# One block for the first attention and the projections, with the own rows turned ahead of the last octet

### What does this kernel compute?

```python
wh = (x @ weight).reshape(n, 8, 64)
e = leaky_relu(awh_i[:, None, :] + awh_j[None, :, :], 0.2) + ((1.0 - adj) * -1e10)[:, :, None]
x1 = layernorm(x + einsum('ijh,jhf->ihf', softmax(e, axis=1), wh))
q, k, v = (einsum('nd,hdk->hnk', x1, W) for W in (Wqs, Wks, Wvs))
scores = einsum('hqk,hmk->hqm', q, k) / 8 + 0.01 * eye - 1e16 * (1.0 - max(adj, eye))
out = layernorm(x1 + einsum('hqm,hmk,hko->qo', softmax(scores), v, Wo))
```

### Which lines change?

The two blocks become one, with no meeting of the engines between them. The own rows are turned in front of the last octet instead of after it; x and Q weights are halved there, in buffers (`k.ring`) that lie over ring slots of the octets. The first group multiplies into a bank of `k.low`, the next three wait for the last unit's evacuation. Group 0 takes its halves in the order of the other groups. The divisors of chunk 1 are computed in the first attention. For chunk 1 VectorE divides and adds, where GpSimd did it tile by tile, and its statistics, root and scale come one group earlier (ScalarE's norm too). V weights load first, then x of chunk 1, K weights and the sums of chunk 1. From chunk 1 on the next chunk's rows are turned after groups 5 and 6, not 4 and 5.

```diff
@@ gat, scalar, after the octets
+            act.wait_ge(own_w_in, 16)
+            act.wait_ge(multiplied, U * OCTS - RING + 1)
+            for kb in range(KB):
+                nc.scalar.activation(k.wh_first[:, kb, :], k.own_w[:, kb].rearrange("p h f -> p (h f)"), ACT.Copy,
+                                     scale=WSCALE).then_inc(k.w_high, 1)
+            for t in range(TC):
+                act.wait_ge(own_normed, TC + t + 1)
+                nc.scalar.copy(k.xTh_first[:, :, t * P:(t + 1) * P], own_turned(t)).then_inc(k.t_high, 1)
@@ gat, vector
+                if u == 6 * H + 3 and j == 1:
+                    near_divisors(1)
...
             dve.wait_ge(den_made, U - 1)
+            for kb in range(KB):
+                dve.wait_ge(k.w_high, kb + 1)
+                nc.vector.scalar_tensor_tensor(out=k.wl_first[:, kb, :], in0=k.own_w[:, kb].rearrange("p h f -> p (h f)"), scalar=WSCALE,
+                                               in1=k.wh_first[:, kb, :], op0=ALU.mult, op1=ALU.subtract).then_inc(k.w_low, 1)
+            for t in range(TC):
+                dve.wait_ge(k.t_high, t + 1)
+                rows = slice(t * P, (t + 1) * P)
+                nc.vector.tensor_tensor(k.xTl_first[:, :, rows], own_turned(t), k.xTh_first[:, :, rows], ALU.subtract).then_inc(k.t_low, 1)
             for half in range(2):
                 evacuate(U - 1, half)
@@ gat, tensor
+                if n == U * OCTS - 1:
+
+                    pe.wait_ge(own_normed, TC)
+                    pe.wait_ge(evac, 2 * (U - 1))
+                    for own in range(TC):
+                        for kb in range(KB):
+                            mm = pe.transpose(k.low[:, own, kb * P:(kb + 1) * P], k.own_x1[:, own, kb * P:(kb + 1) * P], k.identf[:])
+                        mm.then_inc(own_normed, 1)
                 pe.wait_ge(neg_made, n + 1)
...
-            pe.wait_ge(own_normed, TC)
-            pe.wait_ge(evac, 2 * (U - 1))
-            for t in range(TC):
-                for kb in range(KB):
-                    pe.transpose(k.low[:, t, kb * P:(kb + 1) * P], k.own_x1[:, t, kb * P:(kb + 1) * P], k.identf[:])
@@ project_heads
-        return 10 if c == 0 else 4
+        return 10 if c == 0 else 5
...
+        def bank(g):
+
+            return k.low[:, TC - 1] if g == 0 else ps[:, g % 4]
@@ project_heads, sync
+            sp.wait_ge(w_low, KB)
+            gate(sp, k.passed)
+            load_weight(V, Wvs)
+            sp.wait_ge(k.multiplied, MULTIPLIED)
+            gate(sp, k.passed)
+            load_x(1)
             load_weight(K, Wks)
             for b in range(2):
                 sp.wait_ge(k.num_out[b], 16 * (U // 2 - 1))
-            load(1)
+            load_sums(1)
             store_sums(sp, k, scr, U - 2)
             store_sums(sp, k, scr, U - 1)
-            sp.wait_ge(w_low, KB)
-            gate(sp, k.passed)
-            load_weight(V, Wvs)
@@ project_heads, gpsimd
+            pool.wait_ge(k.multiplied, MULTIPLIED)
+            base(1)
             pool.wait_ge(lone_ready, 1)
-            base(1)
-            pool.wait_ge(based, TC)
-            pool.wait_ge(lone_ready, 2)
-            pool.wait_ge(nums_in[1], 16)
-            for t in range(TC):
-                nc.gpsimd.tensor_tensor(nums[:, 1, :, t, :], nums[:, 1, :, t, :],
-                                        rden[:, TC + t, :].unsqueeze(2).to_broadcast([P, H, F]), ALU.mult).then_inc(divided, 1)
-                pool.wait_ge(divided, t + 1)
-                y = xs[:, 1, t].rearrange("p (h f) -> p h f", f=F)
-                nc.gpsimd.tensor_tensor(y, nums[:, 1, :, t, :], y, ALU.add).then_inc(summed, 1)
-            pool.wait_ge(summed, TC)
@@ project_heads, vector
-            for t in range(TC):
-                lower_x(0, t)
-            for kb in range(KB):
-                lower_weight(Q, kb)
             join_low(nc, dve, k, U - 1)
...
-                        elif i == 5:
+                        elif i == 4:
                             for kb in range(KB):
                                 lower_weight(V, kb)
-                        elif i == 7:
+                            divide(1)
+                        elif i == 5:
+                            add(1)
+                        elif i == 6:
                             stats(1, range(TC))
                             variance(1)
-                        elif i == 8:
+                        elif i == 7:
                             scale(1)
@@ project_heads, tensor
                 if g == 0:
-                    pe.wait_ge(t_high, TC)
+                    pe.wait_ge(t_low, TC)
+                if 1 <= g < 4:
+                    pe.wait_ge(k.evac, 2 * U)
@@ project_heads, scalar
-            for t in range(TC):
-                raise_x(0, t)
-            raise_weight(Q)
             act.wait_ge(ones_in, 1)
...
-                    if c == 0 and i == 4:
+                    if c == 0 and i == 3:
                         raise_weight(V)
...
-                        if i == at - 2:
+                        if i == at - 3:
                             take_root(c + 1)
-                        if i in (at - 1, at):
+                        if i in (at - 2, at - 1):
                             for t in range(2):
-                                norm(c + 1, 2 * (i - at + 1) + t)
+                                norm(c + 1, 2 * (i - at + 2) + t)
```

More of the change, by code:

```diff
@@ L180, in front @@
         top_a = s.sb("top_a", [P, H], F32)
-        t1 = s.sb("t1", [P, NT, H], F32)
-        t2 = s.sb("t2", [P, NT, H], F32)
+        t1, t2 = (k.ring[:, 3].rearrange("p t i -> p (t i)").bitcast(F32)[:, n * NT * H:(n + 1) * NT * H].rearrange(
+            "p (n a) -> p n a", a=H) for n in range(2))
         vf = room(2 * NT * H).rearrange("p (z n a) -> p z n a", z=2, a=H)
@@ L552, in gat @@
         step = [k.first_step[:, b] for b in range(FIRST)] + [rest[:, b] for b in range(RING - FIRST)]
-        neg_rest = s.sb("neg_rest", [P, RING - 1, OCT, CW], F8)
-        neg = [k.first_neg[:]] + [neg_rest[:, b] for b in range(RING - 1)]
+        neg_rest = s.sb("neg_rest", [P, RING - FIRST, OCT, CW], F8)
+        neg = [k.first_neg, k.second_neg] + [neg_rest[:, b] for b in range(RING - FIRST)]
         scaled, num = k.scaled, k.num
-        own_lone = s.sb("own_lone", [P, TC, H], F32)
-        own_rden = s.sb("own_rden", [P, TC, H], F32)
+        near_lone, near_rden = k.near_lone, k.near_rden
         own_base = s.sb("own_base", [P, TC, F], F32)
@@ L569, in gat, with own_turned @@
         strip_in = [[s.sem(f"strip_in{b}{g}") for g in range(C // 4)] for b in range(2)]
-        multiplied = s.sem("multiplied")
+        multiplied = k.multiplied
         act_stepped, own_stepped, pos_made, neg_made = (s.sem(n) for n in ("act_stepped", "own_stepped", "pos_made", "neg_made"))
         evac, parted, den_made, num_ready = k.evac, k.parted, k.den_made, k.num_ready
-        own_strip_out, rows_out, own_normed = (s.sem(n) for n in ("own_strip_out", "rows_out", "own_normed"))
+        own_strip_out, rows_out, own_normed = s.sem("own_strip_out"), s.sem("rows_out"), k.own_normed
         num_out = k.num_out
-        own_in, own_w_in, own_part_in, own_part_out, own_step_done = (
-            s.sem(n) for n in ("own_in", "own_w_in", "own_part_in", "own_part_out", "own_step_done"))
+        own_w_in = k.own_w_in
+        own_in, own_part_in, own_part_out, own_step_done = (
+            s.sem(n) for n in ("own_in", "own_part_in", "own_part_out", "own_step_done"))
         own_spread_of = s.sem("own_spread_of")
-        block = ctx.enter_context(nc.Block())
+        block = k.block
         def own_starts(h):
             return H + 2 + 5 * h
+        def own_turned(t):
+            return k.low[:, t].rearrange("p (k n) -> p k n", k=KB)
         def on_vector(n):
@@ L705, in _, with near_divisors @@
             link = Chain(dve, k.chain, k.chained)
[L707 to L713, removed]
+            def near_divisors(c):
+                dve.wait_ge(den_made, H * (c + 1))
+                tiles = slice(c * TC, (c + 1) * TC)
+                link(nc.vector.tensor_scalar(near_lone[:, tiles], k.den[:, tiles, :], 0.0, None, ALU.is_equal))
+                link(nc.vector.tensor_tensor(near_rden[:, tiles], k.den[:, tiles, :], near_lone[:, tiles], ALU.add))
+                link(nc.vector.reciprocal(near_rden[:, tiles], near_rden[:, tiles]))
+                link(nc.vector.tensor_scalar(near_rden[:, tiles], near_rden[:, tiles], k.top_wh[:, 0:1], None, ALU.mult))
             def own_divide(h):
                 dve.wait_ge(own_part_in, 32 * (h + 1))
-                nc.vector.tensor_tensor(own_part[:, 0], own_part[:, 0], own_rden[:, :, h:h + 1].to_broadcast([P, TC, F]),
+                nc.vector.tensor_tensor(own_part[:, 0], own_part[:, 0], near_rden[:, 0:TC, h:h + 1].to_broadcast([P, TC, F]),
                                         ALU.mult).then_inc(own_step_done, 1)
@@ L855, in project_heads @@
     Q, K, V = range(3)
+    MULTIPLIED = U * NT // OCT
```

(64 more changed lines are left out.)

40 lines of the change are left out of this document (19 added, 21 removed).

### What does the profiler show before the change?

How to read it: one execution, slowest core, us unless ns; L and a number is a source line. 1 busy time by engine, 2 the same in 40 slices (tenths; PEclk the granted TensorE clock), 3 DMA queues, 4 the chain that set the end, 5 groups by cost and what they waited for, 6 DMA issues and landing times. The chain is left out here.

```text
span 1658.7 us, 48327 instructions; the slowest of 8 cores (1632.3 to 1658.7 us)
## 1 busy us (share of the span) xinstructions
PE 1583.0 (95%) x20805; PEld 1266.8 (76%) x20805; DVE 1499.1 (90%) x2271; ACT 1359.1 (82%) x2065; POOL 269.0 (16%) x256
## 2 busy tenths in 40 slices
PE   7998999999999999999999999998799999999997
PEld 3344999999999999999999999995344434555554
DVE  4788899999899999999999999998878888889876
ACT  2475999999899999999999899994344338999995
POOL 6765001001001001001001000002634401100010
PEclk9987899999999999999999999999999999999999
DMA  8340922723733725615525611114577636633300
GB/s 255 34 32 32 90 41 38 71 50 43 69 53 37 78 43 55 61 50 54 64 50 49 73 31 52 39 50 139 196 224 219 217 117 157 146 97 73 74 2 26
DMA packets 97028, 136.04 MB, mean 82 GB/s; under 512 B 16487, under 2 KB 78446, under 8 KB 90542
## 3 DMA queue, kind: packets, MB, share of 16 engines
q1 hardware_dynamic: 61744, 111.96, 25.4%
q0 software_dynamic: 34048, 20.98, 16.7%
q10 hardware_dynamic: 1022, 0.01, 0.1%
HBM read 155.79 MB, written 35.86 MB: 116 GB/s over the span
## 5 line engine op out<-in xcount | busy, mean ns | idle before, releaser
L652 ACT ACTIVATE l_first_step<-l_arow,l_steep 128x512 fp8e5<-128x512 f32 x741 | 462.8, 709 | 25.6 <-PE g_acc L808 12.7
L652 ACT ACTIVATE g_rest<-l_arow,l_steep 128x512 fp8e5<-128x512 f32 x768 | 477.5, 708 | 5.5 <-PE g_acc L808 2.7
L808 PE MATMUL g_acc<-l_vals,g_neg_rest 128*128 128x130 f16 x3072 | 361.5, 222 | 2.8 <-issue 2.8
L808 PE MATMUL k_low<-l_vals,g_neg_rest 128*128 128x130 f16 x3072 | 360.8, 222 | 0.0
L808 PEld LDWEIGHTS g_acc<-l_vals,g_neg_rest 128*128 128x128 fp8e4 x3072 | 295.5, 96 | 3.2 <-issue 3.2
L808 PEld LDWEIGHTS k_low<-l_vals,g_neg_rest 128*128 128x128 fp8e4 x3072 | 295.2, 96 | 0.0
L808 PE MATMUL k_low<-l_vals,l_first_step 128*128 128x130 f16 x2048 | 243.2, 220 | 9.4 <-issue 4.7
L808 PE MATMUL g_acc<-l_vals,l_first_step 128*128 128x130 f16 x2048 | 245.0, 220 | 3.5 <-DVE g_neg_rest L692 3.5
L808 PE MATMUL k_low<-l_vals,g_rest 128*128 128x130 f16 x2048 | 241.5, 219 | 0.1
L808 PE MATMUL g_acc<-l_vals,g_rest 128*128 128x130 f16 x2048 | 240.7, 218 | 0.1
L808 PEld LDWEIGHTS k_low<-l_vals,l_first_step 128*128 128x128 fp8e4 x2048 | 202.4, 99 | 5.6 <-DVEq L776 5.0
(11 more groups left out here) (280 smaller groups left out, 3093.4 us busy)
## 6 DMA issues: line engine op xcount, KB each, us to landing
l_arow<-scr_a_i SPq DMA_DIRECT2D x64, 256.0 KB, 4.4
scr_v<-p_vv SPq DMA_DIRECT2D x8, 1032.0 KB, 7.0
k_shared<-adjT POOLq DMA_DIRECT2D x32, 256.0 KB, 15.6
l_strip<-adjT POOLq DMA_DIRECT2D x32, 256.0 KB, 23.6
scr_y<-k_late SPq DMA_DIRECT2D x64, 128.0 KB, 2.7
p_nums<-scr_y SPq DMA_DIRECT2D x7, 1024.0 KB, 7.2
p_xs<-x SPq DMA_DIRECT2D x7, 1024.0 KB, 10.1
l_vals<-xT SPq DMA_DIRECT2D x6, 1024.0 KB, 19.4
```

The source lines that it names most:

```text
L652: ins = nc.scalar.activation(step[n % RING][:, t, :], arow[:, b, :], ACT.Sigmoid, scale=STEEP, bias=k.steep[:, h, OCT * j + t:OCT * j + t ...
L808: mm = pe.matmul(acc[b][:, it, lo:hi], edges[:, t, rows], k.vals[:, OCT * j + t, h, lo:hi], start=j == 0 and t == 0 and lo == 0, stop=j == ...
```

### What were the times without the change?

| | before |
|---|---|
| median of 3 runs | 1654.04 us (1648.16 to 1698.14) |
| the profiled execution's time | 1660.54 us |
| its span on the slowest core (core 6) | 1658.7 us |
| spans of the 8 cores | 1632.3 to 1658.7 us |
| PE busy | 1583.0 us, 95% |
| DVE busy | 1499.1 us, 90% |
| ACT busy | 1359.1 us, 82% |
| POOL busy | 269.0 us, 16% |

### What happened to the run time?

New time over old: 0.9913, so faster.

Over 20 runs each, the kernel after takes 1636.66 us in the median (1629.85 to 1730.02), the kernel before 1650.59 us (1640.2 to 1719.84). The ratio is 0.9913, 95% interval [0.9885, 0.9942]: about 14 us less (0.0087 x 1650.59), between 10 and 19. Both ranges have a slow tail, of runs in which the cores of a die ran at a lower granted clock, and the ratio leaves those runs out.

The account below looks back on a forecast made before the run. TensorE, busy 95% of the span, was taken to bound the kernel; terms 5 + 5 + 1 + 3 - 3 gave about 11 us less (0.7%), so 1643 us, range 1634 to 1655 us, with 0.95 chance of staying within 2%.

Parts of the forecast that it names:

- The boundary's term: Between attention and projections: turning before the last octet, with x and Q weights halved beside it, saves about 5 us.
- the later turning: In later chunks: turning the next rows a group later takes 2 to 3 us off TensorE's waits for normed rows.
- all else in the first chunk: First chunk of projections: 4 to 5 us off the wait, 1 us of clock, about 2 us given back through K weights.
- the other five waits for normed rows: TensorE's waits besides the first chunk's 7.67 us: they sum to 4.6 us, of which 2 to 3 us should go.
- 1 us in the last but one chunk: Given back there: the fourth maximum tile waits for rows just turned, about 1 us.
- 4 to 5 us off the wait: First chunk: TensorE's 7.67 us wait for the normed rows of chunk 1 shrinks by 4 to 5 us.
- 1 us of clock: First chunk: matmuls after the wait, taking 0.63 us at the lower clock, win back 1 us.
- the chain from the statistics to the turn: First chunk: VectorE's chain of short operations from statistics to normed rows stays, some 8 us.
- VectorE's dividing and adding in place of GpSimd's: First chunk: VectorE divides and adds for all heads in two instructions, counted toward 4 to 5 us off the wait.
- a cost to the K weights: First chunk: K weights start behind x of chunk 1 and are wanted earlier, about 2 us given back.
- Given back: Losses of 3 us: about 2 us for later K weights, about 1 us for the last but one chunk's maximum tile.
- the way to 1660 us: First chunk: late K weights and sums hold up VectorE's low halves; TensorE idles over 10 us, its clock falls more often.

### Why was the prediction right on the time and wrong on where it comes from?

I forecast 11 us less, 1643 us from a median before of 1654.04 us; about 14 us less was measured (1650.59 to 1636.66 us, ratio 0.9913 [0.9885, 0.9942]). That the sum came so near is in part luck. The boundary's term held, but I had the later turning at about 2 us net, where it gave over 7 us, and all else in the first chunk at 3 to 4 us net, where it gave about 1 us; the two misses point opposite ways. By the stage of projections, 7.7 + 4.6 + 0.8 = 13.1 us of the 14 us are found again below. In what follows, the stage of projections runs from the end of the first attention's last matmuls to the last projection, 226.7 us before and 211.7 us after in the median of the cores, a turn is the transposing of 256 normed rows between two groups of 12 matmuls, and an octet is 64 matmuls of the first attention. x and the weights are multiplied as a high and a low f16 half, and VectorE makes the low ones. Term by term:

**The main cause of the gain is that chunks 1 to 6 turn the next rows one group later.** Put alone into the kernel before, that edit shortened the stage of projections by 7.3 us (226.7 to 219.4 us, ratio 0.9948 [0.9885, 1.0010]); taken alone out of the kernel after, it cost 7.7 us (211.7 to 219.4 us). My step here was that the other five waits for normed rows sum to 4.6 us, and that 2 to 3 us of them go, at the cost of 1 us in the last but one chunk; both runs have that cost in them. The direction was right and the size was off by about 5 us, for two reasons. I discounted a wait that went entirely: ScalarE's norms are now a whole group ahead of the transposes. And I sized it by the matmuls' row in the table of waits, which lists only the idle time ahead of a turn's first transpose. Per chunk the trace before (median of the cores) has 1.1 us between the last matmul and the first transpose beyond the usual spacing, plus 0.33 us because the turn ran at the pace of ScalarE's norms (1.20 us instead of 0.87 us), plus 0.3 us at and in the second turn: 1.7 us. The distance of two turns says the same without any list of waits: 24.2 us before and 22.5 us after, where eight groups of 12 x 0.2155 us and two turns of 0.87 us need 22.4 us.

**The boundary: 5 us forecast, 4.6 us measured.** The second group of matmuls starts 3.1 us after the first attention's last matmul instead of 9.6 us, of which 1.9 us of turning only moved. Half of the 4.6 us is waiting: the first group starts at 0.5 us instead of 4.8 us, again with the 1.9 us of turning in the latter. The other half is the clock: its 12 matmuls take 2.6 us at 0.22 us each, where they took 4.8 us, most of them 0.43 us apart. With the turning and halving put back behind the last octet, in the merged block, 5.2 us were lost there and 3.5 us at the end of the stage (ratio 0.9963 [0.9896, 1.0029]). So the gain is the work moved beside the last octet; what the missing meeting of the engines between the two blocks adds is at most about 1 us, and not shown.

**The first chunk: 4 to 5 us off the wait and 1 us of clock forecast, with 2 us given back; about 1 us less measured.** With the later turning undone, and so with the boundary and the first chunk as the only gains left, the stage took 219.4 us instead of 226.7 us. Of these 7.3 us, 9.6 - 3.1 = 6.5 us are the boundary, and 0.8 us are left for the first chunk (1.3 us by means over the cores). Up to the turn of the first new rows it was 35.1 - 30.3 = 4.8 us shorter, and behind it 26.2 - 23.5 = 2.7 us longer. The wait for the normed rows went whole. It was 7.67 us on the core that I read, and between 2.7 and 8.9 us on the eight, 5.2 us in the median. But the lower clock was not won back: after the change the matmuls at 0.61 to 0.63 us stand behind the second turn and in front of the next group. And the chain from the statistics to the turn, which I gave as some 8 us, is 1182.60 - 1173.50 = 9.1 us in the rows that I read.

The reason that I gave for the wait's end did not hold either. I put it down to VectorE's dividing and adding in place of GpSimd's. With the sums given back to GpSimd, their statistics and norms a group later, and all the rest as after, the stage took 211.2 us, against 211.7 us: no loss. The other half of it is the load of the next chunk's x, which now goes ahead of the K weights and the sums, and lands 8 us after the last octet. With GpSimd's sums and the old load order the first turn came 42.0 us after the last octet instead of 34.4 us, with a wait of 10.3 to 13.7 us; with VectorE's sums and the old order at 35.5 us. Each of the two would have removed most of the wait alone, which is why removing one showed nothing. The step that failed was to read the earlier x only as a cost to the K weights.

**Given back: 3 us forecast, more measured, and incomplete in kind.** The wait for the K weights' low halves grew from 2.5 to 3.9 us in the median (2.5 to 4.4 us on core 0), but with only the later turning undone, which does not touch it, it was 2.7 us, so about 1 us of this varies from run to run. The maximum tile that waits for rows just turned costs 1.4 us. What I did not have: the second turn waits 0.4 to 3.2 us for VectorE's low halves of x, where it did not wait, and the group behind it 3.7 us instead of 2.4 us. That makes the 2.7 us above. The table of stages shows only 1.6 us of it, as the stretch behind the first turn holds about 1 us of the later turning's gain too. I had named VectorE holding up TensorE by more than 10 us in the first chunk as the way to 1660 us. These waits do sum to 7.9 to 9.4 us on a core, near that mark, but the kernel before idled 8.9 to 13.0 us at the same places, half of it at the first turn. So TensorE idles no more there than it did.

About half of the K weights' wait is not their load. On core 0 after, the first of its four parts, 2.19 us, ends with the first low half, and the other three, 0.78 + 0.63 + 0.85 = 2.3 us, lie between one low half and the next. VectorE makes these halves while GpSimd adds to x, at 1.64 us each (median of four), while the V weights' halves, the same instruction on the same shape, take 0.68 us with GpSimd idle:

```profile
L1119 DVE SCALAR_TENSOR_TENSOR p_wl_rest<-p_w_keys,p_wh_rest x4: 1375/1638/1753, 1130.2 to 1134.7; 128x512 f16<-128x512 f32 x4
L1119 DVE SCALAR_TENSOR_TENSOR p_wl_rest<-k_shared,p_wh_rest x4: 681/682/683, 1138.6 to 1140.4; 128x512 f16<-128x512 f32 x4
```

(One line's instructions by form: minimum, median and maximum ns, first and last start.) This is no cost of the change, though: on core 0 before, the K weights' halves were slowed as well.

```profile
L1086 DVE SCALAR_TENSOR_TENSOR p_wl<-p_w_keys,p_wh x4: 1080/1526/1748, 1131.0 to 1135.2; 128x512 f16<-128x512 f32 x4
```

Nor did the weights come later. Their first low half began 16.4 us after the last octet before and 11.7 us after (median of the cores), 2.8 us sooner without the 1.9 us of turning; but TensorE is there sooner by the boundary's 4.6 us, and so its wait grew. In the run with x loaded last and VectorE's sums, GpSimd works later, and the two change places on the same core:

```profile
L1119 DVE SCALAR_TENSOR_TENSOR p_wl_rest<-p_w_keys,p_wh_rest x4: 682/683/685, 1126.6 to 1128.4; 128x512 f16<-128x512 f32 x4
L1119 DVE SCALAR_TENSOR_TENSOR p_wl_rest<-k_shared,p_wh_rest x4: 1420/1524/1747, 1134.2 to 1138.6; 128x512 f16<-128x512 f32 x4
```

The Trainium skill, SBUF — State Buffer, section "Who interferes with whom", says that a VectorE instruction with two SBUF inputs contends with a GpSimd instruction that reads SBUF, and one with at most one SBUF input, outside the 2-port modes, does not. These rows agree: the slowed instruction has two SBUF inputs, and VectorE's low halves of the products, with one input in PSUM, take 0.69 us in the same stretch of core 0.

### What carries over to other kernels?

The matmuls' row in a table of waits undercounts where TensorE follows its producer step by step: compare the spacing of a repeated unit with what its instructions need, and size the gain by the difference. Read a wait on all cores before it is a term of a sum: one that was 7.67 us on the slowest core was 2.7 to 8.9 us on the eight. When a change has two remedies for one wait, taking one away shows nothing; take both away, and then each. And look at what else runs beside an instruction before its duration is carried to a new place in the schedule.

### What did the runs show of the hardware that was not expected?

The short instructions of the scale chain on 4 elements per lane are as sensitive to GpSimd as the large ones. Before, core 6, beside GpSimd's adds:

```profile
1176.42 0.60 DVE L1113 TENSOR_SCALAR p_tmp<-p_mv 128x4 f32<-128x4 f32 x1
1177.53 0.16 DVE L1120 RECIPROCAL p_rstd<-p_root 128x4 f32<-128x4 f32 x1
1178.39 0.96 DVE L1122 TENSOR_TENSOR p_root<-p_root,p_tmp 128x4 f32<-128x4 f32 x1
1179.39 0.17 DVE L1123 TENSOR_SCALAR p_root<-p_root 128x4 f32<-128x4 f32 x1
1179.59 1.10 DVE L1124 TENSOR_TENSOR p_rstd<-p_rstd,p_root 128x4 f32<-128x4 f32 x1
1180.73 0.96 DVE L1125 SCALAR_TENSOR_TENSOR p_less<-p_mv,p_rstd 128x4 f32<-128x4 f32 x1
```

GpSimd's instructions beside them:

```profile
1175.95 1.04 POOL L1043 TENSOR_TENSOR p_part<-p_lone,k_mean_wh 128x512 f32<-128x512 f32 x1
1177.07 1.26 POOL L1049 TENSOR_TENSOR p_xs<-p_xs,p_part 128x512 f32<-128x512 f32 x1
1178.29 1.04 POOL L1043 TENSOR_TENSOR p_part<-p_lone,k_mean_wh 128x512 f32<-128x512 f32 x1
1179.41 1.26 POOL L1049 TENSOR_TENSOR p_xs<-p_xs,p_part 128x512 f32<-128x512 f32 x1
1180.64 1.04 POOL L1043 TENSOR_TENSOR p_part<-p_lone,k_mean_wh 128x512 f32<-128x512 f32 x1
```

After, core 0, with GpSimd idle:

```profile
1149.47 0.17 DVE L1146 TENSOR_SCALAR p_tmp<-p_mv 128x4 f32<-128x4 f32 x1
1150.55 0.16 DVE L1155 TENSOR_TENSOR p_root<-p_root,p_tmp 128x4 f32<-128x4 f32 x1
1150.74 0.17 DVE L1156 TENSOR_SCALAR p_root<-p_root 128x4 f32<-128x4 f32 x1
1150.95 0.16 DVE L1157 TENSOR_TENSOR p_rstd<-p_rstd,p_root 128x4 f32<-128x4 f32 x1
1151.14 0.16 DVE L1158 SCALAR_TENSOR_TENSOR p_less<-p_mv,p_rstd 128x4 f32<-128x4 f32 x1
```

A two-input instruction of 0.16 us takes about 1 us: it ends only when the GpSimd instruction beside it ends (1178.39 + 0.96 = 1179.35 us, and 1178.29 + 1.04 = 1179.33 us). In the trace before, 163 two-input instructions of this chain began inside one of GpSimd's, over all cores, and 162 of them ended 0.01 to 0.02 us behind it. One input alone does not keep an instruction free of this. The reciprocal at 1177.53 took 0.16 us inside a GpSimd instruction. But the one-input TENSOR_SCALAR at 1176.42 took 0.60 us instead of 0.17 us and ended with GpSimd's (1177.02 and 1176.99 us). The one at 1179.39 kept its 0.17 us, but it began 0.02 us ahead of GpSimd's. The whole chain from the reciprocal to the last product went from 4.2 us to 1.2 us. The Trainium skill, SBUF — State Buffer, section "SBUF: two separate sides", calls this an exclusive lock that is held for the whole instruction, so that the loser waits for all of it; the durations agree with that.
